# Attention products as two 64-row halves in two PSUM banks

## What was changed

Every attention and value matmul becomes two, on partitions 0 to 63 and 64 to 127, the first accumulating into bank 0 and the second into bank 1. The two sums of an attention group are joined by a ScalarE copy of bank 0 to SBUF (`pac`) and a VectorE addition; the two of a value group by two L729 operations, one after the other. Every group uses both banks, so it waits for the eviction of the group just before it. Other waits on the groups' ends are doubled with the new semaphores.

```diff
                 def att_group(m, s):
-                    if gi >= 2:
-                        e.wait_ge(s_pTe, gi - 1)
+                    if gi >= 1:
+                        e.wait_ge(s_pTe, gi)
                     for JJ in range(NUC):
                         x0 = key_chunk(JJ) * D + s * 128
-                        mm = e.matmul(pa[gi % 2].ap()[:, 0:512].rearrange(
-                                          "p (ti q) -> p ti q", q=32),
-                                      x_tok.ap()[:, x0:x0 + 128], et_chunk(m, JJ),
-                                      start=(JJ == 0), stop=(JJ == NUC - 1))
+                        for hf in range(2):
+                            r0 = 64 * hf
+                            mm = e.matmul(pa[hf].ap()[:, 0:512].rearrange(
+                                              "p (ti q) -> p ti q", q=32),
+                                          x_tok.ap()[r0:r0 + 64, x0:x0 + 128],
+                                          et_chunk(m, JJ)[r0:r0 + 64],
+                                          start=(JJ == 0), stop=(JJ == NUC - 1))
+                            if JJ == NUC - 1:
+                                mm.then_inc(s_attg if hf == 1 else s_att0, 1)
                 def vo_group(m, s):
-                    if vi >= 2:
-                        e.wait_ge(s_voe, vi - 1)
+                    if vi >= 1:
+                        e.wait_ge(s_voe, vi)
                     for dc in range(NDC):
...
+                        for hf in range(2):
+                            r0 = 64 * hf
+                            mm = e.matmul(pv[hf].ap()[:, 0:512],
+                                          pT[m % 2].ap()[r0:r0 + 64, dc * 512 + tt * 128:
+                                                         dc * 512 + (tt + 1) * 128],
+                                          w[r0:r0 + 64, v0:v0 + 512],
+                                          start=(dc == 0), stop=(dc == NDC - 1))
             def scalar_a(e):
+                def copy_lower(gi):
+                    e.wait_ge(s_att0, gi + 1)
+                    if gi >= 1:
+                        e.wait_ge(s_pTe, gi)
+                    e.copy(pac.ap()[:, :], pa[0].ap()[:, 0:512]).then_inc(s_pcp, 1)
                 for q in range(NQ):
+                    if q >= LEAD:
+                        copy_lower(q - LEAD)
...
             def vector_a(e):
-                            e.tensor_copy(pT[m % 2].ap()[:, s * 512:(s + 1) * 512],
-                                          pa[gi % 2].ap()[:, 0:512]).then_inc(s_pTe, 1)
+                            e.wait_ge(s_pcp, gi + 1)
+                            e.tensor_tensor(pT[m % 2].ap()[:, s * 512:(s + 1) * 512],
+                                            pa[1].ap()[:, 0:512], pac.ap()[:, :],
+                                            ALU.add).then_inc(s_pTe, 1)
...
-                            e.scalar_tensor_tensor(a, pv[vi % 2].ap()[:, 0:512], r, a,
+                            e.scalar_tensor_tensor(a, pv[0].ap()[:, 0:512], r, a,
+                                                   ALU.mult, ALU.add).then_inc(s_voa, 1)
+                            e.wait_ge(s_voa, vi + 1)
+                            e.scalar_tensor_tensor(a, pv[1].ap()[:, 0:512], r, a,
                                                    ALU.mult, ALU.add).then_inc(s_voe, 1)
```

More of the change, by code:

```diff
@@ L156, in build_nc @@
         s_attg = sem("s_attg")
+        s_att0 = sem("s_att0")
         s_pTe = sem("s_pTe")
@@ L160, in build_nc @@
         s_vog = sem("s_vog")
+        s_vo0 = sem("s_vo0")
         s_voe = sem("s_voe")
+        s_voa = sem("s_voa")
+        s_pcp = sem("s_pcp")
         s_xa = [sem(f"s_xa{tt}") for tt in range(NTT)]
@@ L219, in build_nc @@
             rstd = sb("rstd", [128, 4], F32)
+            pac = sb("pac", [128, TB], F32)
             negh = sb("negh", [128, 1], F32)
@@ L316, in ln1_normalise @@
                     e.wait_ge(s_attg, 8 * NM)
+                    e.wait_ge(s_att0, 8 * NM)
                     e.tensor_copy(h1b3[:, tt * D:(tt + 1) * D], a).then_inc(s_h1b, 1)
@@ L352, in att_group @@
                         x0 = key_chunk(JJ) * D + s * 128
-                        mm = e.matmul(pa[gi % 2].ap()[:, 0:512].rearrange(
-                                          "p (ti q) -> p ti q", q=32),
-                                      x_tok.ap()[:, x0:x0 + 128], et_chunk(m, JJ),
-                                      start=(JJ == 0), stop=(JJ == NUC - 1))
-                        if JJ == NUC - 1:
-                            mm.then_inc(s_attg, 1)
+                        for hf in range(2):
[7 more added lines that the diff above has]
+                                mm.then_inc(s_attg if hf == 1 else s_att0, 1)
                 def vo_group(m, s):
@@ L370, in vo_group @@
                             e.wait_ge(s_vol[eh], 16)
-                    if vi >= 2:
-                        e.wait_ge(s_voe, vi - 1)
+                    if vi >= 1:
+                        e.wait_ge(s_voe, vi)
                     for dc in range(NDC):
                         v0 = (eh * NDC + dc) * 512
[L375 to L381, removed]
+                        for hf in range(2):
[5 more added lines that the diff above has]
+                                          start=(dc == 0), stop=(dc == NDC - 1))
+                            if dc == NDC - 1:
+                                mm.then_inc(s_vog if hf == 1 else s_vo0, 1)
                 def transpose_tile(t):
@@ L455, in bank @@
                     else:
-                        e.wait_ge(s_voe, 8 * NM - 1 + n)
+                        e.wait_ge(s_voe, 8 * NM)
                     return pv[n % 2].ap()[:, 0:512]
@@ L610, in scalar_a @@
                                             ).then_inc(s_xa[tt], 16)
+                for gi in range(NQ - LEAD, NQ):
+                    copy_lower(gi)
                 for k in range(12):
@@ L707, in vector_a @@
                             e.wait_ge(s_attg, gi + 1)
+                            e.wait_ge(s_att0, gi + 1)
                             if m >= 2 and s == 0:
                                 e.wait_ge(s_vog, 8 * (m - 1))
-                            e.tensor_copy(pT[m % 2].ap()[:, s * 512:(s + 1) * 512],
-                                          pa[gi % 2].ap()[:, 0:512]).then_inc(s_pTe, 1)
+                                e.wait_ge(s_vo0, 8 * (m - 1))
+                            e.wait_ge(s_pcp, gi + 1)
+                            e.tensor_tensor(pT[m % 2].ap()[:, s * 512:(s + 1) * 512],
+                                            pa[1].ap()[:, 0:512], pac.ap()[:, :],
+                                            ALU.add).then_inc(s_pTe, 1)
                         if m >= 1:
@@ L719, in vector_a @@
                             e.wait_ge(s_vog, vi + 1)
+                            e.wait_ge(s_vo0, vi + 1)
                             if s == 0:
@@ L838, in sync_a @@
                             e.wait_ge(s_attg, 8 * (hd - 1))
+                            e.wait_ge(s_att0, 8 * (hd - 1))
                         if n == 0:
@@ L866, in sync_a @@
                 e.wait_ge(s_vog, 8 * (NM - 1))
+                e.wait_ge(s_vo0, 8 * (NM - 1))
                 for b in range(NB - 1):
@@ L964, in gpsimd_a @@
                 e.wait_ge(s_attg, 3)
+                e.wait_ge(s_att0, 3)
                 e.dma_start(b1sb.ap(), b1_in.rearrange("(ft p) -> p ft", p=128),
@@ L982, in gpsimd_a @@
                     e.wait_ge(s_vog, 8 * (m - 1) + 6)
+                    e.wait_ge(s_vo0, 8 * (m - 1) + 6)
                     load_vo(m, m % 2, vo_sb, s_vod)
@@ L986, in gpsimd_a @@
                     e.wait_ge(s_vog, 8 * (m - 1) + 8)
+                    e.wait_ge(s_vo0, 8 * (m - 1) + 8)
                     load_vo(m, 1 - m % 2, vo_sb, s_vod)
@@ L1004, in gpsimd_a @@
                 e.wait_ge(s_attg, 8 * (NM - 1))
+                e.wait_ge(s_att0, 8 * (NM - 1))
                 load_vo(NM - 1, 1, vo_last, s_vol)
```

## What the kernel has to compute

```python
xq = jnp.einsum('btd,hrd->bthr', x, Q)          # r = 64, d = 1024
xk = jnp.einsum('bud,hrd->buhr', x, K)
scores = jnp.einsum('bthr,buhr->bthu', xq, xk) / sqrt(dim)
attn = jax.nn.softmax(scores, axis=3)           # u = 4096 keys
att = jnp.einsum('bthu,bud,hde->bte', attn, x, VO)
x = layernorm(x + att)
x = layernorm(x + (gelu(x @ U1 @ V1 + b1) @ U2 @ V2 + b2))
```

## Baseline

| what | value |
|---|---|
| times of three runs | 5218.01, 5357.04, 6123.18 us |
| profiled execution: time, span | 5213.36 us, 5211.8 us |
| spans of the eight cores | 5198.5 to 5211.8 us, granted clock 0.992 to 0.995 |
| busy: TensorE matmul, weight load | 98%, 42% |
| busy: VectorE, ScalarE, GpSimd | 68%, 24%, 4% |
| chain that ended last | TensorE 94%: L353 67%, L375 16%, L331 5% |
| L353, attention matmuls | x16384, busy 3636.8 us, mean 380 ns |
| L375, value matmuls | x3698 recorded, busy 907.1 us, mean 379 ns |
| L331, score matmuls on 64 rows | x2048, busy 311.6 us, mean 383 ns |
| L710, eviction of an attention group | x512, mean 690 ns |
| L678, rescale in every second step | x256, mean 753 ns |
| second reduction of the two shown steps | starts at 2517.84 us |

### Profiler output for the unedited kernel

How to read it: one execution, slowest core, us unless ns; L and a number is a source line. 1 busy time by engine, 2 the same in 40 slices (tenths; PEclk the granted TensorE clock), 3 DMA queues, 4 the chain that set the end, 5 groups by cost and what they waited for, 6 DMA issues and landing times.

```text
span 5211.8 us, 67298 instructions; the slowest of 8 cores (5198.5 to 5211.8 us)
## 1 busy us (share of the span) xinstructions
PE 5092.0 (98%) x24075; PEld 2193.0 (42%) x24448; DVE 3531.2 (68%) x3360; ACT 1253.8 (24%) x1474; POOL 231.2 (4%) x288
## 2 busy tenths in 40 slices
PE   8899999999999999999999999999999999999998
PEld 4344444444434444444434444444444444444443
DVE  2777777777777777777777777777776777777534
ACT  3222222222222222222222222222222222222125
POOL 0100000000000000000000000000000000000022
PEclk9999999999999999999999999999999999999999
DMA  8575566556666666666676566656665665566562
GB/s 148 155 175 150 148 157 152 148 147 156 152 169 157 153 149 146 156 155 146 144 182 152 147 151 156 151 148 150 156 161 158 159 154 147 145 157 155 126 122 81
DMA packets 556517, 784.15 MB, mean 150 GB/s; under 512 B 50112, under 2 KB 463936, under 8 KB 556192
## 3 DMA queue, kind: packets, MB, share of 16 engines
q1 hardware_dynamic: 329648, 337.93, 26.3%
q0 software_dynamic: 147632, 157.71, 21.5%
q10 hardware_dynamic: 78912, 284.20, 14.0%
HBM read 632.83 MB, written 298.84 MB: 179 GB/s over the span
## 4 chain that ended last, share of the span: by engine, by line
PE 94%; DVE 2%; DMA 2%; issue 1%; ACT 1%; POOL 0%; ACTq 0%; SPq 0%; DVEq 0%; POOLq 0%
PE pa L353 67%; PE pv L375 16%; PE ps_sc L331 5%; PE pa L406 1%; PE pv L406 1%; PE pa L506 1%; PE ps_sc L488 1%; DMA hb_d<-h1b 1%; DVE nm L666 1%; ACT Es L585 0%; PE ps_sc L394 0%; DMA vo_sb<-hb_d 0%; DVE Et L658 0%; DMA ET<-k 0%; PE pv L468 0%
## 5 line engine op out<-in xcount | busy, mean ns | idle before, releaser
L353 PE MATMUL pa<-ET,x_tok 128*128 128x512 bf16 x16384 | 3636.8, 380 | 6.6 <-DVE att L695 6.6
L353 PEld LDWEIGHTS pa<-ET,x_tok 128*128 128x128 bf16 x16384 | 1564.7, 98 | 2045.1 <-issue 236.9
L658 DVE STREAM_TRANSPOSE Et<-Es 128x2048 bf16<-128x2048 bf16 x512 | 1183.5, 2312 | 47.3 <-DVE Es L678 45.8
L666 DVE TENSOR_REDUCE nm<-ps_sc 128x1 f32<-128x2048 f32 x512 | 1167.5, 2280 | 2.0 <-PE ps_sc L331 1.8
L585 ACT ACTIVATE Es<-ps_sc,nm 128x2048 bf16<-128x2048 f32 x256 | 503.6, 1967 | 1791.6 <-DVE nm L666 1261.4
L375 PE MATMUL pv<-vo_sb,pT 128*128 128x512 bf16 x3698 | 907.1, 379 | 17.6
L710 DVE CAST pT<-pa 128x512 bf16<-128x512 f32 x512 | 353.5, 690 | 656.3 <-PE pa L353 656.3
L729 DVE SCALAR_TENSOR_TENSOR att<-pv,rz,att 128x512 f32<-128x512 f32 x512 | 384.2, 750 | 555.9 <-PE pv L375 555.8
L375 PEld LDWEIGHTS pv<-vo_sb,pT 128*128 128x128 bf16 x4032 | 394.5, 98 | 475.7
L582 ACT ACTIVATE f<-nm,nM 128x1 f32<-128x1 f32 x256 | 75.6, 295 | 1882.1 <-DMA ET<-et_d 995.5
L585 ACT ACTIVATE Es<-ps_sc,nM 128x2048 bf16<-128x2048 f32 x256 | 498.6, 1948 | 0.0
(11 more groups left out here) (90 smaller groups left out, 951.9 us busy)
## 6 DMA issues: line engine op xcount, KB each, us to landing
et_d<-Et ACTq DMA_DIRECT2D x512, 512.0 KB, 3.1
ET<-et_d SPq DMA_DIRECT2D x2048, 128.0 KB, 3.3
vo_sb<-vo POOLq DMA_DIRECT2D x126, 1024.0 KB, 15.0
xkh<-xk_d SPq DMA_DIRECT2D x128, 256.0 KB, 8.5
x_tok<-x POOLq DMA_DIRECT2D x8, 1024.0 KB, 61.7
xqh<-xq_d SPq DMA_DIRECT2D x128, 64.0 KB, 9.1
h_d<-att ACTq DMA_DIRECT2D x12, 512.0 KB, 6.4
att<-x ACTq DMA_DIRECT2D x12, 512.0 KB, 7.3
```

Source lines behind the costliest of these rows:

```text
L353: mm = e.matmul(pa[gi % 2].ap()[:, 0:512].rearrange("p (ti q) -> p ti q", q=32), x_tok.ap()[:, x0:x0 + 128], et_chunk(m, JJ), start=(JJ == ...
L658: e.transpose(Et[half].ap().rearrange("p (j J q) -> p j J q", j=4, q=32), Es[half].ap().rearrange("p (J j k) -> p j J k", j=4, k=32)).then ...
L666: e.tensor_reduce(st(nm[half], n), ps_sc.ap()[:, :], axis=mybir.AxisListType.X, op=ALU.max, negate=True).then_inc(s_mx, 1)
```

## Measured

The kernel now needs 3.2% more time.

| | before | with the change |
|---|---|---|
| times of three runs (us) | 5218.01, 5357.04, 6123.18 | 5380.93, 5381.45, 5382.91 |
| span of the profiled execution (us) | 5211.8 | 5379.4 |
| granted clock of the eight cores | 0.992 to 0.995 | 0.990 to 0.992 |
| TensorE's share of the chain that ended last | 94% | 47% |

The kernel became slower: ratio 1.0315, 95% interval 1.0285 to 1.0345. The ratio is taken against about 5217 us; the median of before, 5357 us, is not a base for it, since here and in the experiments runs in which the chip had granted one die a clearly lower clock are left out of every comparison.

The account below looks back on a forecast made before the run. The prediction took TensorE to bound the kernel's middle, with the new eviction stalling every second step: 256 x 0.5 = 128 us added to 5218 us gives 5346 us, stated as 5350 us, range 5220 to 5600 us.

Parts of the forecast that it names:

- The two halves of a product take what one matmul took: Attention and value products on TensorE: two 64-row halves together take about 0.216 us, like one 128-row matmul.
- The argument from the score burst: Score burst on 64 rows: four matmuls done in 0.60 us, 383 ns for one, so different row halves run side by side.
- Reduction start to store issued 6.74 us, with copy and addition 8.35 us: Step with the rescale: VectorE's reduction to ScalarE's store 6.74 us; copy (0.69 us) and addition (about 0.75 us) bring 8.35 us.
- The reduction starts 3.65 us after an attention group's end, and the next-but-one group may start 12.2 us after that end: Eviction chain: reduction delayed by a second L729, about 0.9 us; addition ends at 12.0 us, group starts at 12.2 us.
- TensorE's steps stay at 9.28 us, so the stall in every second step is 0.5 us: Attention group start: 12.2 us against 9.28 + 2.36 = 11.64 us before, some 0.5 us stall; the step without rescale catches up.
- the opposite case: Copy reached earlier, no group waits, steps without 128/64-row changes save up to 0.1 us each: about 5170 us; chance faster 0.07.
- 256 regular stalls are the whole loss: Whole kernel: 256 stalls of 0.5 us make 128 us, added to 5218 us for 5346 us.
- The base: Starting time of the sum: 5218 us for the kernel before, to which 128 us were added.

## Afterwards

### Why the prediction was right in its mechanism and too low in its sum

The main cause, shown: the new eviction of an attention group hangs on ScalarE's copy, the copy stands in ScalarE's order behind a store that waits for VectorE's transpose, and the transpose had moved back by VectorE's second value addition. In every second step the next attention group started 0.89 us later than TensorE was ready. With the copy alone moved ahead of the store, all the rest of the change kept, the kernel went from 1.0315 to 0.9895 times the kernel before. With the copy left behind the store and one of the two value additions left out it took 5156 to 5159 us, 0.988 times the kernel before. Either part alone cost a regular step at most 0.03 us; together they make a chain of 19.01 us for two steps, for which TensorE needs 2 x 9.06 us. Against the 18.56 us that two steps took before, that is 115 us of the 167.6 us between the two spans.

- **The two halves of a product take what one matmul took.** Right. An attention group took 6.91 us instead of 6.92 us, with 64 matmuls instead of 32. The argument from the score burst holds by its 0.60 us for four matmuls, where four that follow at 0.216 us would need 3 x 0.216 + 0.38 = 1.03 us, and not by the 383 ns of one: a full matmul also lasts 380 ns.
- **Reduction start to store issued 6.74 us, with copy and addition 8.35 us.** Right: the store was issued by 2515.29, 6.74 us after the reduction's start at 2508.55, and the addition ended at 2516.81, 8.26 us after it. The copy took 0.59 us, not 0.69 us. The terms named, 6.74 + 0.69 + 0.75, make 8.18 us; the other 0.17 us of the 8.35 us have no source, and the gaps between store, copy and addition were 0.15 and 0.09 us.
- **The reduction starts 3.65 us after an attention group's end, and the next-but-one group may start 12.2 us after that end.** Right but for 0.1 us: 3.69 us and 2516.96 - 2504.86 = 12.10 us were measured.
- **TensorE's steps stay at 9.28 us, so the stall in every second step is 0.5 us.** This step failed. Steps without a stall took 9.06 us, and the stall, against TensorE's own readiness, was 0.89 us. What was forecast as the saving of the opposite case, "up to 0.1 us" for steps without changes between 128 and 64 rows, was 0.22 us and belonged in the sum. The loss of two steps came out near all the same, and not by luck: their length is the chain's 12.10 us and one attention group's 6.91 us, 19.01 us, in which TensorE's saving has no place, so the stall grew by what was saved. By the forecast's own figures two steps lose 12.2 - 11.64 = 0.56 us, rounded there to 0.5 us, or 128 us in all; measured were 0.45 us, or 115 us.
- **256 regular stalls are the whole loss.** This is the step by which the total came out too low: 5346 us against 5381 us. Some 52 us of the loss lie elsewhere, against 13 us forecast too much for the regular stalls. At the end of each block of queries ScalarE issues two more stores ahead of the copy and VectorE normalises rows ahead of the reduction, and groups waited 2.6 to 4.8 us; this adds about 23 us beyond the regular loss. The first eight steps, without a value group to fill the wait, and the last twelve, with two such stores ahead of one copy, add about 11 us beyond it, the time after the start of the last attention group 9.5 us, the rest is spread over the other steps. The forecast looked at two regular steps and multiplied.
- **The base.** The sum was built on the run of 5218 us, so 5350 us meant 2.5% slower, where 3.15% were measured; set beside the median of the three runs of the kernel before, 5357 us, it forecasts no change at all. It should have named its base with the forecast and given the ratio.

The forecast's strongest case to the other side named both parts, the copy reached earlier and no changes of row count, and put it at 5170 us. Moving the copy gave that, with 5149 to 5180 us, but the figure is near by luck: steps were shorter by 0.21 us and not by 0.1 us, which would save 108 us over 512 steps, and the kernel took only 59 us less than the one before on the same chip (5148.91 against 5207.73 us), since the block ends, the first and last steps and the part behind the attention took some back. This case was not what the change did, as the copy stood behind the store.

Where the 0.22 us come from: with only the attention products in halves, or only the value products, each step has two changes between 128 and 64 rows, and it took 9.28 and 9.27 us, like the 9.28 us of the kernel before, which has two as well. With all products on 64 rows it took 9.06 or 9.07 us wherever no group waited. The time also lies at the changes: from the start of an attention group to that of the value group it took 7.00 and 7.01 us with a change between them, 6.90 to 6.92 us without; from value group to burst 1.82 and 1.83 us with one, 1.73 and 1.74 us without; from burst to attention group 0.53 and 0.54 us with one, 0.43 and 0.44 us without, where no group waited (medians over the traces). In the timelines a weight load after such a change starts with its matmul, while within one row count and without a stall it starts 0.2 us ahead. That each change costs about 0.1 us is so shown; what the array does meanwhile is not. The Trainium skill, "TensorEngine Tiling (Array Packing)", section "Key Properties", says that changing the tiling mode, not just the tile, drains TensorE. The traces agree that a change costs time, 0.09 to 0.11 us each; that this is the draining they do not show.

The same page of the Trainium skill, section "PSUM Bottleneck", says that tiling speeds up TensorE but not the evacuation of PSUM, and that after a 4x speedup the copy out of PSUM may become the bottleneck. Here the evacuation held up every second step although TensorE's speed in the products was unchanged, since each group now left two banks to read. But the doubled reading was not enough for it: with the copy ahead of the store both banks were still read, and no regular step waited.

### What to carry to other kernels

When an eviction gains a link on another engine, look at what stands ahead of that link in the engine's own order; here one store issue, waiting for VectorE, cost 4% between two orders of the same instructions (1.0315 against 0.9895 times the kernel before). When a chain closes on itself, as here over two steps, its length alone sets the pace, and savings outside it go into the wait. Row halves of full products were no gain in TensorE's rate here, but as other work between them was on 64 rows anyway, they took away the changes of row count. To forecast a total, walk the chain through the irregular steps too, and give it as a ratio to a named run.

### What the runs showed of the hardware that was not expected

- 64 alternating 64-row matmuls with their weight loads kept the pace of 32 full ones (128x512 outputs): 6.91 us against 6.92 us, with 89,856 recorded TensorE instructions in all where there were 48,523.
- Two changes between 128 and 64 rows in a step cost 0.22 us of 9.28 us, that is 2.4%.
- ScalarE copied a 128x512 f32 bank to SBUF in 586 ns, where its activation with a bias of the same shape (L645) took 688 ns.
